# A gated grid convolution on one core: the gate product moved between two products of a bank, the head reordered, and every transfer of x on the sync engine's queue in one fixed order

**Profile.** How to read it: one execution, slowest core, us unless ns; L and a number is a source line. 1 busy time by engine, 2 the same in 40 slices (tenths; PEclk the granted TensorE clock), 3 DMA queues, 4 the chain that set the end, 5 groups by cost and what they waited for, 6 DMA issues and landing times.

```text
span 754.3 us, 7893 instructions
## 1 busy us (share of the span) xinstructions
PE 706.0 (94%) x1788; PEld 316.7 (42%) x1788; DVE 703.8 (93%) x748; ACT 657.0 (87%) x1022; POOL 351.5 (47%) x549
## 2 busy tenths in 40 slices
PE   2499999999999999999999999999999999999996
PEld 0244444444444444444444444444444444444442
DVE  5689999999999999999999999999999999999994
ACT  6579999989999988999998999998999998999971
POOL 2715543455543455543355443355553355554350
PEclk9999999999999999999999999999999999999998
DMA  8989999999999999999999999999999999998647
GB/s 349 429 340 396 420 424 413 422 421 429 411 427 411 426 429 413 410 427 411 429 425 405 427 413 429 423 423 423 408 426 404 428 428 410 426 422 348 251 196 307
DMA packets 28991, 302.85 MB, mean 402 GB/s; under 512 B 3344, under 2 KB 3984, under 8 KB 4624
## 3 DMA queue, kind: packets, MB, share of 16 engines
q1 hardware_dynamic: 14688, 151.26, 48.9%
q10 hardware_dynamic: 14256, 151.07, 47.5%
HBM read 151.32 MB, written 150.99 MB: 401 GB/s over the span
## 4 chain that ended last, share of the span: by engine, by line
PE 86%; issue 6%; ACT 4%; DMA 2%; ACTq 2%; SPq 1%; DVE 0%; DVEq 0%
PE ps L682 64%; PE ps L685 18%; DMA x_slots<-in_x 2%; PE ps_gate L663 2%; PE ps_mean L644 1%; ACTq L314 1%; ACT w_scaled L284 1%; ACT junk L251 1%; ACT expz L276 1%; PE ps_gate L658 1%; PE ps_gate L653 0%; SPq L226 0%; ACT expz L278 0%; DVE x_slots L532 0%; ACTq L312 0%
## 5 line engine op out<-in xcount | busy, mean ns | idle before, releaser
L682 PE MATMUL ps<-s_ring,w_scaled 128*128 128x512 f32 x1152 | 547.0, 603 | 6.7 <-issue 6.7
L251 ACT ACTIVATE junk<-x_slots,shift 128x1536 bf16<-128x1536 f32 x192 | 300.3, 1564 | 4.5 <-DMA x_slots<-in_x 1.2
L682 PEld LDWEIGHTS ps<-s_ring,w_scaled 128*128 128x128 f32 x1152 | 210.0, 191 | 224.1 <-issue 224.1
L303 ACT ACTIVATE x_slots<-ps,bias 128x1024 f32<-128x1024 f32 x189 | 208.0, 1101 | 21.5 <-PE ps L682 14.7
L510 DVE TENSOR_TENSOR s_ring<-s_ring,x_slots 128x1425 f32<-128x1425 f32 (+2 forms) x96 | 214.1, 2230 | 0.1
L499 DVE SCALAR_TENSOR_TENSOR s_ring<-x_slots 128x2976 f32<-128x2976 f32 x64 | 211.4, 3303 | 2.3 <-DMA x_slots<-in_x 2.1
L685 PE MATMUL ps<-x_slots,w_plus_eye 128*128 128x512 f32 x372 | 189.9, 592 | 0.0
L532 DVE SCALAR_TENSOR_TENSOR x_slots<-ps,bias,x_slots 128x1024 f32<-128x1024 f32 x99 | 126.5, 1279 | 10.8 <-PE ps L682 10.8
L436 POOL TENSOR_TENSOR s_ring<-s_ring,edge 128x64 f32<-128x64 f32 x32 | 13.4, 418 | 223.4 <-DVE s_ring L510 223.4
L519 DVE SCALAR_TENSOR_TENSOR s_ring<-x_slots 128x3072 f32<-128x3072 f32 x32 | 107.4, 3355 | 0.8 <-PE ps L682 0.4
L685 PEld LDWEIGHTS ps<-x_slots,w_plus_eye 128*128 128x128 f32 x372 | 70.7, 190 | 89.0 <-issue 89.0
(11 more groups left out here) (53 smaller groups left out, 333.2 us busy)
## 6 DMA issues: line engine op xcount, KB each, us to landing
x_slots<-in_x SPq DMA_DIRECT2D x95, 1536.0 KB, 11.2
out<-x_slots ACTq DMA_DIRECT2D x95, 1536.0 KB, 11.5
x_slots<-in_x SPq DMA_DIRECT2D x2, 768.0 KB, 5.6
out<-x_slots ACTq DMA_DIRECT2D x3, 512.0 KB, 5.4
fc<-in_fc SPq DMA_DIRECT2D x2, 64.0 KB, 11.7
mean_mix<-in_mean_mix ACTq DMA_DIRECT2D x1, 64.0 KB, 5.1
gcn_w<-in_gcn_w SPq DMA_DIRECT2D x1, 64.0 KB, 11.1
eye<-in_eye SPq DMA_DIRECT2D x1, 64.0 KB, 12.4
```

What stands on the lines that cost most here:

```text
L251: nc.scalar.activation(junk[:, :], x_third(t, 0, h * HPIX, HPIX), ACT.Square, bias=of(shift, t), accum_out=stat(t, SQUARES + h)).then_inc( ...
L303: nc.scalar.activation(x_chunk(t, q), ps_chunk(q), ACT.Identity, bias=of(bias, t)).then_inc(act_took, 1)
L682: last = nc.tensor.matmul(bank, w_scaled[t % 2][:, :], s_third(t, j, pixel, BANK), start=how != SEEDED, stop=how != MIXED, skip_group_chec ...
```

**Timings so far.**

- median of 3 executions: 755.24 us (755.22 to 756.25)
- the profiled execution: 756.14 us
- its span, first to last instruction: 754.3 us
- PE, DVE, ACT, POOL busy: 94%, 93%, 87%, 47% of the span
- HBM read and written: 151.3 MB and 151.0 MB
- TensorE clock granted: 1.00 in all but the ends

**Task.**

```python
# x: (32, 128, 96, 96)
v = group_norm(x)                          # groups of 4 channels, per image
y = v.mean(axis=(2, 3))                    # (32, 128)
y = sigmoid(relu(y @ w_fc1.T) @ w_fc2.T)   # squeeze and excite, hidden width 8
xw = (v * y[:, :, None, None]) @ gcn_w     # over channels
# each pixel: the sum of itself, its upper and its left neighbour,
# every edge weighted by the inverse roots of both degrees
out = x + aggregate(xw) + gcn_b
```

**Patch.** The stores leave ACT's program and go to SP, between the loads. The order on SP is: all twelve thirds of images 0 to 3; then for each image t store (t, 0), two loads (from t = 1 on), store (t, 1), store (t, 2), one load. The parameters come in one transfer. `mix_gate` goes one product earlier, between the two products of bank 0 of place 8. In the head DVE waits for the repaired top third before `add_up(1, 0)`. POOL does the three steps on the first row ahead of `ends`, and of those on the first column.

```diff
-            for dst, src in ((fc1, fc1_dram), (fc2, fc2_dram), (gcn_w, gcn_w_dram), (gcn_b, gcn_b_dram), (eye, eye_dram)):
-                sp.dma_start(dst[:, :], src).then_inc(params_in, 16)
-            for n in range(THIRDS, IMAGES * THIRDS):
+            sp.dma_start(params[:, :], params_dram).then_inc(params_in, 16)
+            def store(t, j, parts=1):
...
+            for n in range(THIRDS, SLOTS * THIRDS):
                 load(n // THIRDS, n % THIRDS)
+            loads = ((n // THIRDS, n % THIRDS) for n in range(SLOTS * THIRDS, IMAGES * THIRDS))
...
+            for t in range(IMAGES):
+                store(t, 0)
+                if t:
+                    load_next(2)
+                store(t, 1)
+                store(t, 2, PER_THIRD if t == LAST else 1)
+                load_next(1)
...
@@ scalar
-                if t:
-                    store(t - 1, 2)
...
-                    store(t, 0)
...
-                    store(t, 1)
...
@@ gpsimd, edges_of_x
+                nc.gpsimd.tensor_scalar(row_15[:, :], row, 1.5, 0.0, ALU.mult, ALU.add).then_inc(edge_steps, 1)
+                nc.gpsimd.tensor_scalar(r[:, 0, 0:1], row[:, 0:1], 3.0, 0.0, ALU.mult, ALU.add).then_inc(edge_steps, 1)
+                pool.wait_ge(edge_steps, done + 1)
+                nc.gpsimd.tensor_tensor(r[:, 0, 1:W], row_15[:, 1:W], row_15[:, 0:W - 1], ALU.add).then_inc(edge_steps, 1)
+                ends(t)
+                wait_x(pool, t, 0)
                 nc.gpsimd.tensor_scalar(half_col[:, :], x_rows(t, 0, H)[:, :, 0], 0.5, 0.0, ALU.mult,
                                         ALU.add).then_inc(edge_steps, 1)
-                nc.gpsimd.tensor_scalar(row_15[:, :], row, 1.5, 0.0, ALU.mult, ALU.add).then_inc(edge_steps, 1)
-                nc.gpsimd.tensor_scalar(r[:, 0, 0:1], row[:, 0:1], 3.0, 0.0, ALU.mult, ALU.add).then_inc(edge_steps, 1)
...
@@ vector
-            dve.wait_ge(params_in, N_PARAMS)
+            dve.wait_ge(params_in, 16)
             scale_gate(0)
+            dve.wait_ge(s_ready[0], S_STEPS[0])
             add_up(1, 0)
...
@@ tensor, mix_chunk
                     last = nc.tensor.matmul(bank, w_scaled[t % 2][:, :], s_third(t, j, pixel, BANK),
                                             start=how != SEEDED, stop=how != MIXED, skip_group_check=how == SEEDED)
+                    if (q, b, 0) in after:
+                        after[q, b, 0]()
                     if how == MIXED:
...
-                    after[6, 0] = lambda: mix_stats(t + 1)
-                    after[7, 1] = lambda: mix_hidden(t + 1)
-                    after[8, 0] = lambda: mix_gate(t + 1)
-                    after[8, 1] = lambda: mix_bias(t + 1)
+                    after[6, 0, 1] = lambda: mix_stats(t + 1)
+                    after[7, 1, 1] = lambda: mix_hidden(t + 1)
+                    after[8, 0, 0] = lambda: mix_gate(t + 1)
+                    after[8, 1, 1] = lambda: mix_bias(t + 1)
```

More of the change, by code:

```diff
@@ L4 @@
 from contextlib import ExitStack
+from itertools import islice
 IMAGES, CH, H, W = 32, 128, 96, 96
@@ L224, in _, with load_next @@
             load(0, 2)
-            for dst, src in ((fc1, fc1_dram), (fc2, fc2_dram), (gcn_w, gcn_w_dram), (gcn_b, gcn_b_dram), (eye, eye_dram)):
-                sp.dma_start(dst[:, :], src).then_inc(params_in, 16)
-            for n in range(THIRDS, IMAGES * THIRDS):
-                load(n // THIRDS, n % THIRDS)
+            sp.dma_start(params[:, :], params_dram).then_inc(params_in, 16)
+            def store(t, j, parts=1):
+                n = TPIX // parts
+                for part in range(parts):
+                    qs = third_at(t, j)
+                    for q in qs if parts == 1 else qs[part:part + 1]:
+                        wait_taken(sp, t, q)
+                    if t and part == 0:
+                        sp.wait_ge(out_stored[j], 16 * t)
+                    at = j * TPIX + part * n
+                    sp.dma_start(out_dram[t, :, at:at + n], x_third(t, 0, at, n)).then_inc(out_stored[j], 16)
+            for n in range(THIRDS, SLOTS * THIRDS):
+                load(n // THIRDS, n % THIRDS)
+            loads = ((n // THIRDS, n % THIRDS) for n in range(SLOTS * THIRDS, IMAGES * THIRDS))
+            def load_next(count):
+                for t, j in islice(loads, count):
+                    load(t, j)
+            for t in range(IMAGES):
[5 more added lines that the diff above has]
+                load_next(1)
+            sp.wait_ge(out_stored[0], 16 * IMAGES)
+            sp.wait_ge(out_stored[1], 16 * IMAGES)
+            sp.wait_ge(out_stored[2], 16 * (LAST + PER_THIRD))
         @block.scalar
@@ L283, in scale_weights @@
                     act.wait_ge(chunk_mixed, (t - 1) * CHUNKS)
-                nc.scalar.activation(w_scaled[t % 2][:, :], gcn_w[:, :], ACT.Identity,
+                nc.scalar.activation(w_scaled[t % 2][:, :], gcn_w, ACT.Identity,
                                      scale=of(scale, t)).then_inc(w_ready, 1)
@@ L303, in take @@
                 nc.scalar.activation(x_chunk(t, q), ps_chunk(q), ACT.Identity, bias=of(bias, t)).then_inc(act_took, 1)
[L305 to L314, removed]
             act.dma_start(mean_mix[:, :], mean_mix_dram).then_inc(mean_mix_in, 16)
@@ L453, in _ @@
                 if t + 1 < IMAGES:
-                    ends(t + 1)
                     edges_of_x(t + 1)
@@ L574, in scale_gate @@
                     dve.wait_ge(chunk_mixed, (t - 1) * CHUNKS)
-                nc.vector.scalar_tensor_tensor(out=w_plus_eye[t % 2][:, :], in0=gcn_w[:, :], scalar=of(scale, t),
-                                               in1=eye[:, :], op0=ALU.mult, op1=ALU.add).then_inc(w_plus_eye_ready, 1)
+                nc.vector.scalar_tensor_tensor(out=w_plus_eye[t % 2][:, :], in0=gcn_w, scalar=of(scale, t),
+                                               in1=eye, op0=ALU.mult, op1=ALU.add).then_inc(w_plus_eye_ready, 1)
             TOP_ROWS = TROWS // 2
@@ L657, in mix_gate @@
                 pe.wait_ge(hidden_ready, t + 1)
-                nc.tensor.matmul(mixed(t, MIXED_GATE), fc2[:, :], of(hidden, t), start=True,
+                nc.tensor.matmul(mixed(t, MIXED_GATE), fc2, of(hidden, t), start=True,
                                  stop=True).then_inc(gate_mixed, 1)
@@ L688, in mix_chunk @@
                         last.then_inc(chunk_mixed, 1)
-                    if (q, b) in after:
-                        after[q, b]()
+                    if (q, b, 1) in after:
+                        after[q, b, 1]()
             pe.wait_ge(mean_mix_in, 16)
```

52 lines of the change are left out of this document (21 added, 31 removed).

**After the run.** Change in run time: -1.7%.

| | before | after |
|---|---|---|
| median of 6 executions | 755.23 us | **742.62 us** (741.28 to 744.51) |
| ratio after / before | | 0.9831, interval 0.9816 to 0.9846 |
| profiled execution, its span | 756.14, 754.3 us | 743.66, 741.7 us |

The forecast was 744.4 us in a range of 734.5 to 755. It held; some of its steps did not, as the account behind the experiments shows.

A forecast was written before the change was run, and what follows sets the result against it. The prediction took the transfers, at 420.3 GB/s, as the bound: third (31, 0) lands at 670.7, plus 72.8 to the end gives a span of 743.5, plus 0.94 gives 744.4 us; range 734.5 to 755.

The forecast's parts named there:

- The gate product: Change of images: gate product one product earlier brings w_scaled 0.82 us earlier; PE gains 0.79 us, a period of 21.70.
- The 22.06 us below which DVE could not go: DVE per image: its only real idle time, 0.43 us ahead of L549, taken from 22.49 us.
- The head: Before the first chunk: POOL's repairs shrink to some 0.3 + 0.4 us and PE begins near 26.0, 6.2 us earlier.
- up to 0.6 us: Head: parameters in one transfer bring the statistics forward by this much, kept for the range.
- The transfers decide: Middle: transfers at 420.3 GB/s set the pace; third (31, 0) lands at 670.7, with 72.8 us to the end.
- some 2 us: Read at L486: spare time left for the load of third (t + 3, 0), gone within some five images.
- The first rival: Transfers run clean at 428 GB/s in the fixed order and the engines decide: 736.1 us, chance 0.20.
- The third rival: Head: repairs still meet a DVE pass or PE waits for the next third, hole stays: 747.4 us, chance 0.10.
- The order put at nothing: SP's queue: one queue with loads and stores in turn was given the average 420 GB/s of the middle.
- The second rival: One queue pays a 0.85 us slow stretch in every image, 22.90 us per image: 757.8 us, chance 0.12.
- The transfers have no spare time: Kernel before, 80 to 690 us: DMA engines always busy (share 1.01) at 420 GB/s, 9.44 MB per 22.49 us image.

The follow-up runs named there:

- b1_gate_only: The kernel before with the gate product moved one product earlier and nothing else: 745.27 us, ratio 0.9854.
- a5_no_dve_wait: The kernel after without DVE's wait ahead of add_up(1, 0) in the head: 747.98 us, ratio 0.99.
- b3_queue_only: The kernel before with stores and loads in SP's fixed order and the parameters in one transfer, head and gate product as before: 760.59 us, ratio 1.0068.
- a1_thin_stores: The kernel after with stores leaving out the last 128 of 3072 pixels of each third, same engine work: 734.16 us, ratio 0.9698.
- b4_head_gate: The kernel after with the stores back in ACT's program and the loads alone on SP: 739.91 us, ratio 0.9788.
- a3_load_early: The kernel after with the load of (t + 4, 0) ahead of store (t, 2) instead of behind it: 741.81 us, ratio 0.9822.
- c2_transfers_two_queues: The transfers of the kernel after without any computation, stores on ACT's queue and loads on SP's: 710.52 us.
- a4_reversed: The kernel after with the images read and written in reverse order, image 31 first: 743.36 us, ratio 0.9837.
- a2_gate_back: The kernel after with the gate product back behind the second product of its bank: 753.85 us, ratio 0.9972.
- c1_transfers_one_queue: The transfers of the kernel after without any computation, in its order on SP's one queue: 712.26 us.

**Why the prediction came out as it did.**

**The gate product: right on PE, wrong on DVE.** A gain of 0.79 us per image was forecast for PE, to a period of 21.70; `b1_gate_only` shows 21.8 us, 0.69 less than before, with PE busy for 180 us on end. The idle time at the bias product went from 17.2 to 1.5 us, 0.52 us per image. The 22.06 us below which DVE could not go were wrong. I subtracted the one gap that the profile names, and DVE had more slack than that: the earlier trace rows had it busy for 589.68 of 610 us, which is 21.7 us of an image of 22.49. It had little consequence for the time, because the transfers need longer than either.

**The head: the mechanism right, the term too small.** 6.2 us were forecast, 7.2 measured. The copy and the addition of the first row (L429 and L431, now L433 and L435) took 0.26 and 0.39 us, near the 0.3 and 0.4 forecast. The 1.0 us more is a start of everything earlier: L471 reads at 20.11 us without a wait, against 21.18 behind 0.82 us of waiting for the third in the kernel before. That term, "up to 0.6 us", had been kept out of the sum. `a5_no_dve_wait` shows that DVE's wait is worth 3.1 of the 7.2 us, and that the last repair is back at 3.39 us without it. The other 4.1 came with POOL's new order and the single transfer of the parameters, to which the sum gave nothing at PE's start; the wait in POOL's old order was not run. Nor are the two repairs always the ones that meet the pass: in `b3_queue_only`, whose head is that of before, two POOL steps ahead of them took 3.44 and 3.25 us (L421 and L423), the repairs 0.26 and 0.38, and PE began at 32.45 us all the same. The Trainium skill (SBUF — State Buffer, Who interferes with whom) says that a VectorE instruction with two inputs in SBUF and a GpSimd instruction that reads SBUF exclude each other, the second blocking for the whole of the first. The trace agrees: the repair takes 3.39 us beside the pass and ends at 28.06, 0.2 us behind it, and it takes 0.39 us without it.

**The transfers decide: right.** Third (31, 0) was forecast to land at 670.7 and was read at 669.48; from there to the end are 741.7 - 669.5 = 72.2 us, forecast 72.8. DVE waits at the instruction named. `a1_thin_stores` shows it from the other side: 4% fewer bytes stored, 8.5 us gone, and the engines' work unchanged. The waits begin at 87 us, though, and not after the sixth image: the "some 2 us" of spare time were not there. In the chain above the load is issued 15.7 us ahead of the read and takes 15.57 us to land; in the kernel before it was issued 16.9 us ahead and took 11.2. The first rival (736.1 us) would have had a rate of 428 GB/s to the end; it held to 260 us only. The third rival fell with the head: the repairs met no pass and the hole closed.

**The order put at nothing: wrong, by some 3 us.** The sum gave the one queue the rate of the kernel before. With the stores in ACT's program the same kernel takes 739.91 us, 2.7 less (3.2 by the ratios). The queue alone, on the kernel before, costs 4.9 us. What the trace shows of the mechanism is where SP stands. The waits of SP in the kernel after:

```profile
SPq L188 <- ACT x_slots L326: 314.4, 62, 23.6
...
SPq L188 <- DVE x_slots L535: 248.6, 33, 10.2
...
SPq L214 <- DMA out<-x_slots: 64.2, 29, 3.8
```

It waits 563 us for chunks to be taken out of PSUM (314.4 + 248.6), with the loads behind them in its program, and 64 us for a slot to be free. Loads take 14.4 us from issue to landing (median), where they took 11.2 and 12.1 in `b4_head_gate`. That this is the cause of the 3 us is argued only, and two things speak against it. SP waits as long in `b4_head_gate`, 626.5 us, there for stores to land and nothing else. And `a3_load_early` moved one load of three out from behind one store and gained nothing that is clear of noise. The second rival, that the order itself costs something, was right in sign and far off in size (757.8 us); its slow stretch in every image would have given 9.44 / 22.90 = 412 GB/s, and the first window shows 428.

**"The transfers have no spare time": wrong as a reading of the earlier trace rows.** The share was 1.01 at 420 GB/s in the kernel before, and it is 1.01 at 415 GB/s in `b3_queue_only`, at 427 in `b1_gate_only` and at 430 in `c2_transfers_two_queues`; the earlier trace rows themselves have it at 376 and at 428 GB/s. The 420 were what engines with a period of 22.49 us ask for: on the same two queues `b1_gate_only` moved 427. So the forecast put the engines' demand in the place of the transfers' limit, and it was luck that the two lie so near: the kernel after moved 428 GB/s early and 420 afterwards, 423 on average, with the cost of the order in it. With two queues the same sum would have missed by more (739.91 us).

The Trainium skill (DMA: Bandwidth & Descriptors, Issuing engines are not separate DMA queues) says that the transfers of all issuing engines run on the same 16 DMA engines. The two runs without computation agree, 712.26 against 710.52 us.

**Open.** What sets the rate, 415 to 429 GB/s in windows of 180 us of the kernels with computation and 428 to 430 in those without it. In the kernel after it falls from 428 to some 420 GB/s behind the first 260 us. It isn't the addresses (`a4_reversed`), two queues do not remove it (`b4_head_gate`: 427, 425, 422), and it isn't in every kernel (`a5_no_dve_wait`: 422 throughout). Why `a2_gate_back`, with engines slower than the transfers of the kernel after, gets 416 GB/s and still waits for thirds is open too, and so is why the order costs what it does. A kernel without computation whose stores are released at the engines' pace would separate the pacing from the engines' reading and writing of SBUF; it wasn't tried.

**What to carry to other kernels.**

A DMA share of 1.0 doesn't say that the transfers are at their limit: run the transfers alone, or look at what the same queues moved in a stretch where more was asked of them. When a bundle of edits gains, measure each part alone and each part taken out; here a good bundle held one edit that cost some 3 us. When a small read ties an engine to a load, first give the read a later place, and look at what gap it was filling. The idle time that a profile names is not all the slack an engine has: busy time per period is the safer bound.

**What the runs showed of the hardware.**

- The 16 DMA engines show a share of 1.01 at every rate from 415 to 430 GB/s, and in a stretch of 7 us at 376. The share of busy time does not show what they could still move.
- Loads and stores in turn, without computation, run at 430 GB/s on two queues and at 428 to 430 on one (`c2_transfers_two_queues`, `c1_transfers_one_queue`), about as fast as the loads alone of the head, 428.
- With computation the same order on one queue gives 428 GB/s in the first 260 us and 420 after (the kernel after), 422 throughout where PE starts 3.1 us later (`a5_no_dve_wait`), and 415 to 417 where PE still loses its time at the change of images (`a2_gate_back`, `b3_queue_only`).
- A 128x96 addition on POOL takes 0.39 us by itself (the kernel after, and the steady state of before) and 3.39 to 3.46 us beside a DVE pass of 3.3 us (`a5_no_dve_wait`, before); starting 0.16 us after the pass is enough.
